# GpSimd's order of work in block 0, and which engine issues two of the last stores

### Which function is being tuned?

```python
def absmean(W):                       # ternary weights
    gamma = mean(abs(W)) + 1e-6
    return sign(W / gamma) * minimum(round(abs(W / gamma)), 1)

x0  = layernorm(x)                                    # no scale, no bias
sig = sigmoid(x0 @ W_ret + b_ret)
ret = scan(0.5 * sig[t] + 0.5 * ret[t - 1])           # along the tokens
h   = layernorm(x0 + ret) * s1 + bias1
z   = h + gelu_tanh(h @ W1 + b1) @ W2 + b2
x1  = x + layernorm(z) * s2 + bias2
x2  = layernorm(x1)
g   = gelu(x2 @ absmean(W_fc).T)
out = x1 + (layernorm(g) * ln_w + ln_b) @ absmean(W_proj).T
```

### What was edited?

In `first_layers` GpSimd's two passes of block 0's residual are split: the multiplication stays ahead of `hidden_normalised(1)`, the addition comes behind it. Of the five small scales the first (w2_scale) comes ahead of `next_x(2)`, the other four behind it. The multiplication of block 1's residual comes ahead of `x2_out(0)`, its addition behind it. At the end, SyncE issues the stores of tiles 2 and 1 of the last block, ScalarE those of tiles 3 and 0.

```diff
@@ sync
-                    for n, t in enumerate((2, 3, 1, 0) if b == LAST else range(0, TILES, step)):
-
-                        if (b, t) == (LAST, 0):
-                            sp.wait_ge(first_out_ready, 1)
-                        else:
-                            sp.wait_ge(y_ready, nth(b, TILES, (n + 1) * step))
+                    for n, t in ((1, 2), (3, 1)) if b == LAST else ((n + 2, n) for n in range(0, TILES, step)):
+
+                        sp.wait_ge(y_ready, nth(b, TILES, n))
                         sp.dma_start(tokens(out_flat, b, t, step), y[:, b % 2, t:t + step])\
                             .then_inc(y_stored[b % 2], 16)
@@ gpsimd
+            def first_scale():
+
+                pool.wait_ge(b1_ready, 1)
+                pool.tensor_scalar(w2_scale[:], pow2[:, S_W2:S_W2 + 1], pow2[:, S_GELU:S_GELU + 1],
+                                   PART_SCALE ** -2, ALU.mult, ALU.mult).then_inc(scales_done, 1)
+
             def output_scales():
 
                 pool.wait_ge(b1_ready, 1)
                 pool.wait_ge(loaded["cols"], 16)
-                pool.tensor_scalar(w2_scale[:], pow2[:, S_W2:S_W2 + 1], pow2[:, S_GELU:S_GELU + 1],
-                                   PART_SCALE ** -2, ALU.mult, ALU.mult).then_inc(scales_done, 1)
...
             def residual(b):
 
+                residual_multiplied(b)
+                residual_added(b)
+
+            def residual_multiplied(b):
+
                 pool.wait_ge(xhat_ready, nth(b, 1, 1))
                 if b == 0:
                     pool.wait_ge(xhat_first, 1)
                 pool.tensor_tensor(h_res[:, b % 2], xhat[:], over_tiles(s1_row), ALU.mult).then_inc(hmul_done, 1)
+
+            def residual_added(b):
+
                 pool.wait_ge(hmul_done, nth(b, 1, 1))
                 pool.tensor_tensor(h_res[:, b % 2], h_res[:, b % 2], over_tiles(hbias_row), ALU.add)\
                     .then_inc(hres_ready, 1)
...
             def first_layers():
 
                 hidden_normalised(1)
+                residual_added(0)
+                first_scale()
+                next_x(2)
                 output_scales()
-                next_x(2)
                 three_parts()
                 inverse_root("z", 0)
                 pick_rows()
 
                 pool.wait_ge(x1_ready, 1)
                 first_bias(1)
+                residual_multiplied(1)
 
                 x2_out(0)
-                residual(1)
+                residual_added(1)
                 hidden_normalised(2)
...
             pool.wait_ge(rows_ready, 2)
-            residual(0)
+            residual_multiplied(0)
             first_layers()
@@ scalar, behind its last activation
+                act.wait_ge(y_ready, nth(LAST, TILES, 2))
+                act.dma_start(tokens(out_flat, LAST, 3, 1), y[:, LAST % 2, 3:4]).then_inc(y_stored[LAST % 2], 16)
+                act.wait_ge(first_out_ready, 1)
+                act.dma_start(tokens(out_flat, LAST, 0, 1), y[:, LAST % 2, 0:1]).then_inc(y_stored[LAST % 2], 16)
```

More of the change, by code:

```diff
@@ L306, in loads_of, with tokens @@
             return 16 * (b // 2) if b % 2 == 0 else 16 * (b // 2 + 1)
+        def tokens(flat, b, first=0, tiles=TILES):
+            return flat[b * TOK + first * P:b * TOK + (first + tiles) * P, :].rearrange("(t p) d -> p t d", p=P)
         @block.sync
         def _(sp):
-            def tokens(flat, b, first=0, tiles=TILES):
-                return flat[b * TOK + first * P:b * TOK + (first + tiles) * P, :].rearrange("(t p) d -> p t d", p=P)
             def load(b):
```

### What does the profiler show before the change?

How to read it: one execution, slowest core, us unless ns; L and a number is a source line. 1 busy time by engine, 2 the same in 40 slices (tenths; PEclk the granted TensorE clock), 3 DMA queues, 4 the chain that set the end, 5 groups by cost and what they waited for, 6 DMA issues and landing times.

```text
span 201.5 us, 3626 instructions; the slowest of 8 cores (200.4 to 201.7 us)
## 1 busy us (share of the span) xinstructions
PE 189.3 (94%) x1299; PEld 129.6 (64%) x1299; DVE 159.7 (79%) x375; ACT 142.0 (70%) x225; POOL 166.8 (83%) x200
## 2 busy tenths in 40 slices
PE   7699999999999999999999999999999999999960
PEld 2338666678456686677656786667676776567750
DVE  0798969997999997996695938835399669987992
ACT  2256989994787478997476535757599989797900
POOL 3437779998964898989999999899969897998971
PEclk9999999999999999999999999999999999999995
DMA  4499920300002100000000000110000000300113
GB/s 139 102 334 302 280 75 0 106 3 2 3 0 41 63 3 2 0 0 3 0 0 0 3 0 0 59 49 0 2 5 2 0 3 0 104 0 3 52 52 104
DMA packets 7569, 9.54 MB, mean 47 GB/s; under 512 B 512, under 2 KB 6912, under 8 KB 7552
## 3 DMA queue, kind: packets, MB, share of 16 engines
q1 hardware_dynamic: 7408, 9.31, 14.9%
q10 hardware_dynamic: 144, 0.02, 0.1%
HBM read 7.22 MB, written 2.10 MB: 46 GB/s over the span
## 4 chain that ended last, share of the span: by engine, by line
PE 43%; POOL 13%; DVE 11%; issue 3%; DVEq 0%; POOLq 0%
PE ring L1264 18%; PE acc L1264 17%; POOL work L469 4%; PE front L1226 2%; PE front L1394 2%; POOL x L397 2%; DVE g2T_lo L1058 2%; POOL h_res L483 2%; DVE bn L939 1%; PE front L1264 1%; POOL h_res L481 1%; DVE work L1044 1%; DVE ret L979 1%; DVE y L1033 1%; POOL xhat L397 1%
## 5 line engine op out<-in xcount | busy, mean ns | idle before, releaser
L702 ACT ACTIVATE ring<-ring,b_full,w_scale 128x512 f32<-128x512 f32 x32 | 23.9, 748 | 20.4 <-PE ring L1264 20.3
L469 POOL TENSOR_TENSOR work<-work,square 128x512 f32<-128x512 f32 x26 | 33.0, 1270 | 2.9
L1264 PE MATMUL acc<-w_hi,g1T_lo 128*128 128x256 f16 x128 | 34.9, 273 | 0.0
L1264 PE MATMUL acc<-w_lo,g1T_hi 128*128 128x256 f16 x128 | 34.9, 273 | 0.0
L1264 PE MATMUL acc<-w_hi,g1T_hi 128*128 128x256 f16 x128 | 34.9, 273 | 0.0
L1140 DVE SCALAR_TENSOR_TENSOR g1T_lo<-ring,part_inv,g1T_hi 128x512 f16<-128x512 f32 x32 | 23.4, 737 | 9.8 <-ACT g1T_hi L706 9.8
L1058 DVE SCALAR_TENSOR_TENSOR g2T_lo<-ring,gate_col,g2T_hi 128x512 f16<-128x512 f32 x32 | 23.8, 743 | 4.5 <-ACT square L691 3.0
L1264 PE MATMUL ring<-xhT_hi,w_lo 128*128 128x512 f16 x64 | 24.2, 379 | 0.0
L1264 PE MATMUL ring<-xhT_hi,w_hi 128*128 128x512 f16 x64 | 24.2, 379 | 0.0
L669 ACT ACTIVATE ring<-ring 128x512 f32<-128x512 f32 x32 | 19.1, 596 | 5.6 <-PE ring L1264 5.6
L738 ACT ACTIVATE g2T_hi<-ring,gate_col 128x512 f16<-128x512 f32 x32 | 22.0, 687 | 1.1
(11 more groups left out here) (245 smaller groups left out, 474.3 us busy)
## 6 DMA issues: line engine op xcount, KB each, us to landing
x_in<-x_dram SPq DMA_DIRECT2D x3, 512.0 KB, 5.8
out_dram<-y SPq DMA_DIRECT2D x6, 256.0 KB, 2.8
w_raw<-L_attn_W_dram SPq DMA_DIRECT2D x2, 512.0 KB, 7.9
x<-L_attn_W_dram SPq DMA_DIRECT2D x1, 1024.0 KB, 12.3
wfc_raw<-L_ffn_W_fc_dram SPq DMA_DIRECT2D x1, 1024.0 KB, 9.6
wproj_raw<-L_ffn_W_proj_dram SPq DMA_DIRECT2D x2, 512.0 KB, 11.8
rows<-rows_dram SPq DMA_DIRECT2D x1, 640.0 KB, 9.8
x_in<-x_dram SPq DMA_DIRECT2D x2, 256.0 KB, 4.0
```

The lines of the kernel that those rows point to most:

```text
L469: pool.tensor_tensor(total, total, square[:, square_home(b, c)], ALU.add).then_inc(sq_added, 1)
L702: act.activation(g[:], g[:], ACT.Gelu_apprx_tanh, bias=b1_full[:, c:c + 1], scale=w1_scale[:, 0:1]).then_inc(gelu1, 1)
L1264: mm = pe.matmul(dst, lhsT, rhs, start=first and n == 0, stop=last and n == len(parts) - 1, **kw)
```

### How fast was the old version?

| | |
|---|---|
| time, median of 2 runs | 203.75 us (203.52 to 203.98) |
| the profiled execution's own time | 203.4 us |
| its span, the 8 cores | 200.4 to 201.7 us |
| granted TensorE clock, the 8 cores | 0.986 to 0.994 |
| TensorE busy | 189.3 us, 94% |
| VectorE busy | 159.7 us, 79% |
| ScalarE busy | 142.0 us, 70% |
| GpSimd busy | 166.8 us, 83% |

### What did the forecast say?

TensorE, busy for 94% of the span, was taken to bound the kernel. Three waits (0.75 us) and the stores (0.5 us) together gave 1.25 us, so 203.75 less 1.25 is 202.5 us, range 201.7 to 203.7 us.

### Did it help?

The edit saved 0.75% of the run time.

The changed kernel took 201.77 us (median of 11 runs, 201.35 to 202.95), the kernel before 203.37 us (10 runs beside it). The ratio is 0.9925 with a 95% interval of 0.9908 to 0.9942: 1.6 us by the medians, clear of the measurement's noise and less than 1%.

The account below looks back on a forecast made before the run.

Parts of the forecast that it names:

- three waits: TensorE's late transposes around block 0 (block 1's xhat, x0, block 2's xhat): all should go, 0.1 + 0.41 + 0.24 = 0.75 us.
- the rest of GpSimd's haste: GpSimd's work coming sooner beyond what removes TensorE's waits: claimed to be off the path, its sum of work unchanged.
- the stores: At the end, two of four stores on ScalarE: last issue begins near 198.2 us, not 198.7, 0.5 us less.
- second and third wait: Transposes of x0 and block 2's xhat waiting for GpSimd, 0.41 and 0.24 us, both to go.
- the first wait: Block 1's xhat transpose, about 0.1 us late behind GpSimd's normalising; xhat some 2.4 us sooner with the addition behind it.
- The way to the other side: GpSimd's passes hold up VectorE's, low parts reach TensorE late: one 2.35 us block, less what is won, gives about 204.9 us.

### Why was the prediction right in size, and where its steps missed?

**The main cause.** The kernel became 0.75% faster (0.9925, 0.9908 to 0.9942) because TensorE, which is busy for 94% of the span, no longer waits at three transposes between 48 and 80 us; the third of them starts 1.34 us sooner, and the last tile is finished 1.36 us sooner. With GpSimd's new order alone and the old stores the kernel took 0.9934 of the time before (0.9908 to 0.9959), and its last tile was finished 1.38 us sooner, counted from the same pass of GpSimd. The stores took 0.36 us more off the tail, the stretch from the last finished tile to the end of the span (2.99 to 2.63 us); alone they made no difference that the times could show (0.9987, 0.9967 to 1.0007).

**Forecast and outcome.** The prediction said 203.75 less 1.25, 202.5 us, within 201.7 to 203.7. Measured were 201.77 us, 1.6 us less than the 203.37 us beside it. That TensorE bounds the kernel, that its three waits go, that the rest of GpSimd's haste is off the path, and that the stores are worth a few tenths, held. Luck had a part in how near the number came: one term was too small and one too large, as told below, and of the 0.73 us between 202.5 and 201.77, 0.38 us is the time of the kernel before, which was 203.75 us in 2 runs and 203.37 us in 10.

**Mis-sized: the three waits, 0.75 us, were 1.34 us.** The prediction added the idle times that the profile's rows show before the three transposes, 0.1 + 0.41 + 0.24. The transposes started 0.28, 0.88 and 1.34 us sooner, so the steps are 0.28, 0.60 and 0.46 us. Each is some 0.2 us more than its row. A matmul's row gives 0.38 us while the next one starts 0.22 us behind it (0.27 and 0.11 us for the shorter ones ahead of the first transpose), so an idle time that is counted from the row's end leaves out about 0.16 us in which the next matmul could have begun; the transposes behind the second and third wait also took slightly longer (1.09 against 1.04 us). The Trainium skill, "Perfetto Trace Analysis", section "Tensor Engine Instruction (MATMUL, LD_WEIGHTS)", says that a matmul's end in the profile is estimated from the instruction's size; this trace is in keeping with it, as its rows overlap by 0.16 us, though an overlap alone does not show how the end was made.

**Not in the prediction: what a part is worth.** It joined one wait to each part (the addition behind xhat, the four scales behind x, the product of block 1's residual in the idle time) and added them. For the whole change that adding holds; read as prices of the parts it fails, because the waits stand in a row. With everything in place but block 1's product, TensorE reached block 2's xhat transposes sooner and waited 0.86 us there in place of 0.24; the last tile came 0.33 us sooner. With the product alone it came 0.41 us sooner. With both it came 1.38 us sooner, nearly twice the 0.74 of the two. Behind the others, the product is worth 1.05 us. What sets block 2's xhat, without the product ahead of x2, is a chain over VectorE and GpSimd (z, x1, their statistics, x2, the residual's two passes, xhat), which came only some 0.3 us sooner (xhat done 41.30 us from the mark against 41.61), while TensorE came 0.87 us sooner.

**Wrong: the cause of the first wait.** The prediction said that block 1's transposes start late because GpSimd adds before it normalises. The kernel before with nothing but one VectorE pass moved, and GpSimd's order untouched, started them 0.28 us sooner too, as much as the whole change. What held them was the collision of GpSimd's addition with the VectorE pass that makes half of the ternary weights: the pass took 2.65 us in place of 1.28, and the threshold which stands behind it in VectorE's order, and for which the transposes also wait, ended at 47.93 us, just after xhat at 47.88. The new order all but removes the collision by putting small operations of GpSimd beside the pass (the pass took 1.28 us, one of them 0.43 in place of 0.23), and so xhat came 2.8 us sooner, not 2.4. Both ends were needed: xhat and the threshold came within 0.05 us of each other, so by these rows bringing one of them forward would have given no more than that.

**Mis-sized: the stores, 0.5 us, were 0.36 us.** The last issue did move as far as forecast, from about 0.6 us behind the last tile to 0.06 us. But the tail also holds the transfers, and they took longer: on core 7 the span ended 2.3 us behind the start of the last issue before (198.5 to 200.8 us) and 2.55 us after (197.55 to 200.1 us). The mean rates while the stores run, in 40 slices from 190 to 202 us, on core 7 before:

```profile
GB/s 0 0 0 0 0 0 0 0 0 0 0 0 0 0 0 0 17 321 348 188 0 0 0 0 0 0 102 307 259 232 324 208 290 24 0 0 0 0 0 0
```

and after:

```profile
GB/s 0 0 0 0 0 0 0 0 0 0 0 0 0 0 0 99 341 348 86 0 0 0 0 0 0 198 301 338 341 338 232 0 0 0 0 0 0 0 0 0
```

The last four stores ran at 208 to 324 GB/s with gaps of issue between them, and now run at 301 to 341 GB/s, near the 348 GB/s that a single store reached in its fullest slice on the same core. That the rate now limits them is read from these rows, not tried. The Trainium skill, "DMA: Bandwidth & Descriptors", section "Issuing engines are not separate DMA queues", says that issuing from several engines saves only the time of issue; the trace agrees, with 0.36 us gained where the last issue came some 0.55 us sooner.

**The way to the other side** was that GpSimd's passes fall on VectorE's. They did so already before, and one collision stays in the changed kernel, off TensorE's path: GpSimd's `var_eps_h` of block 2 takes 1.05 us in place of 0.19 at 71.92 us on core 1, beside the second weights' pass. Before, the same pass held the second residual addition as long, 3.22 us in place of 2.36, so there the change neither won nor lost.

### What carries over to other kernels?

When an engine is nearly always busy, its waits are paid in series: before pricing a part of a change, ask which wait will take up what it gives, and bring the later input forward too. Read a wait of pipelined matmuls from start to start, not from the modelled end. Where an operation takes much longer than its like, look at what the other engine of the pair VectorE and GpSimd ran at that moment; and when cores start unevenly, count marks from a common early instruction, which showed differences of 0.3 to 0.4 us that the times hardly showed.

### What did the runs show of the hardware?

VectorE's ternary pass, which reads two large tensors from SBUF, and GpSimd's passes over SBUF tensors did not run side by side. When GpSimd's residual addition had begun first, the pass took 2.65 us in place of 1.28; when a pass was under way, the addition took 3.22 us in place of 2.36, and operations of 0.2 us took 1.05:

```profile
72.14 1.50 DVE L913 SCALAR_TENSOR_TENSOR qproj<-wproj_raw,thr,work 128x1024 f16<-128x1024 f32 x1
```

```profile
72.63 3.22 POOL L483 TENSOR_TENSOR h_res<-h_res,rows 128x1024 f32<-128x1024 f32 x1
```

VectorE's `g1T_lo`, with one of its large inputs in PSUM, took 0.72 us beside the same addition, as elsewhere. The Trainium skill, "SBUF — State Buffer", section "Who interferes with whom", says that an instruction of VectorE with two inputs in SBUF and one of GpSimd that reads SBUF exclude each other, and that whichever starts first keeps the port to its end. The trace agrees for the long GpSimd passes: in the kernel before, the pass ended 1.09 us after the addition did (44.12 against 43.03 us), where it needs 1.28 by itself. It does not for every operation of GpSimd: in the changed kernel `rstd_h`, the root of four numbers per partition, ran from 40.84 to 41.87 us, and the pass that began at 41.02 us, while it ran, still took 1.28 us. Why that one did not hold it stays open. The issue of one store by ScalarE took 0.35 to 0.46 us, as SyncE's did (0.34 to 0.46).
